# Two-branch transformer step on one core: token copies moved to DMA, rotary halves in their own banks, VectorE's dependent steps interleaved, all engine orders changed

**Profiler page.** One profiled execution on the slowest core, in us unless ns is written; L12 is line 12 of the kernel. 1 busy time (PEld: TensorE's weight loads), 2 busy tenths in 40 slices (PEclk: granted clock), 3 DMA queues, 4 the chain that ended last, 5 costly groups with the idle time before them and its releaser, 6 DMA issues.

```text
span 1834.7 us, 46707 instructions
## 1 busy us (share of the span) xinstructions
PE 1724.7 (94%) x19280; PEld 1015.4 (55%) x19280; DVE 1550.4 (85%) x3401; ACT 1091.1 (59%) x1936; POOL 1154.4 (63%) x543
## 2 busy tenths in 40 slices
PE   3899999999999999999999999999999999999986
PEld 1556555555555555556555555555555555555553
DVE  5989899989999888999897899998797797797752
ACT  1657557566576475665655657656566576576561
POOL 2776677666766766767666676685475575565540
PEclk8899999999999999999999999999999999999987
DMA  4000001000001000000100000100000010000001
GB/s 112 2 2 2 2 2 47 2 16 2 2 2 47 1 17 2 2 2 2 47 2 16 1 2 2 47 2 17 1 2 2 3 46 4 11 2 1 2 2 46
DMA packets 23059, 23.98 MB, mean 13 GB/s; under 512 B 2080, under 2 KB 20160, under 8 KB 22080
## 3 DMA queue, kind: packets, MB, share of 16 engines
q1 hardware_dynamic: 22848, 20.99, 4.0%
HBM read 19.93 MB, written 1.05 MB: 11 GB/s over the span
## 4 chain that ended last, share of the span: by engine, by line
PE 83%; DVE 11%; issue 3%; ACT 1%; DMA 1%; POOL 1%; POOLq 0%; DVEq 0%; SPq 0%; ACTq 0%
PE banks L485 18%; PE banks L382 17%; PE banks L470 12%; PE banks L409 7%; PE banks L522 7%; PE banks L439 7%; PE banks L455 4%; PE banks L534 4%; PE banks L395 2%; DVE oraw L941 2%; PE banks L433 1%; DVE ss L978 1%; DVE sm L1003 1%; DVE negm L1001 1%; DVE st L863 1%
## 5 line engine op out<-in xcount | busy, mean ns | idle before, releaser
L1189 POOL TENSOR_TENSOR rot<-rot,ny 128x1024 f32<-128x1024 f32 x192 | 365.3, 1903 | 298.5 <-DVE ny L858 288.2
L1179 POOL TENSOR_TENSOR rot<-rot,ms 128x1024 f32<-128x1024 f32 x192 | 453.8, 2363 | 65.2 <-DVE ms L968 65.2
L382 PE MATMUL banks<-wqk,xsa 128*128 128x512 f32 x768 | 409.3, 626 | 20.1 <-DMA wqk<-in_wqkv 13.3
L485 PE MATMUL banks<-yT,mh 128*128 128x512 f32 x768 | 351.0, 596 | 0.0
L963 DVE TENSOR_TENSOR rot<-banks,tab 128x512 f32<-128x512 f32 x384 | 260.0, 677 | 106.7 <-ACT sq L684 103.4
L729 ACT ACTIVATE yT<-banks 128x512 f32<-128x512 f32 x384 | 210.6, 594 | 182.1 <-PE banks L470 180.6
L1199 POOL TENSOR_TENSOR pn<-sm,rinv 128x1024 f32<-128x1024 f32 x96 | 182.7, 1903 | 210.7 <-DVE rinv L1015 210.7
L684 ACT ACTIVATE sq<-banks 128x512 f32<-128x512 f32 x384 | 229.3, 600 | 126.1 <-PE banks L382 126.1
L968 DVE TENSOR_TENSOR ms<-banks,tab 128x256 f32<-128x256 f32 x768 | 286.2, 414 | 0.0
L470 PE MATMUL banks<-pT,xd 64*128 64x256 f32 x1536 | 254.0, 411 | 4.6 <-issue 1.8
L409 PEld LDWEIGHTS banks<-consts,rot 128*128 128x128 f32 x1536 | 181.5, 142 | 111.9 <-issue 100.9
(11 more groups left out here) (105 smaller groups left out, 2100.6 us busy)
## 6 DMA issues: line engine op xcount, KB each, us to landing
wqk<-in_wqkv SPq DMA_DIRECT2D x6, 1024.0 KB, 5.1
wv_s<-in_wvt SPq DMA_DIRECT2D x6, 512.0 KB, 6.5
wo_s<-in_wo SPq DMA_DIRECT2D x6, 512.0 KB, 7.7
w_s<-in_w SPq DMA_DIRECT2D x6, 341.0 KB, 3.0
w_s<-in_w SPq DMA_DIRECT2D x6, 192.0 KB, 3.0
out<-rot SPq DMA_DIRECT2D x4, 256.0 KB, 2.5
qk_vec<-in_qks SPq DMA_DIRECT2D x6, 128.0 KB, 4.3
tab_base<-in_ftab SPq DMA_DIRECT2D x1, 512.0 KB, 3.4
```

Of the source, the lines that this page charges most:

```text
L382: mm(ps[:, PROJ_BANK[i], :], xsa[:, c:c + P], wqk[:, n * 512:(n + 1) * 512], start=True, stop=True).then_inc(S["qk_full"], 1)
L485: last = mm(ps[:, 7, :], mh[:, e, p, :], yT[:, e, p, :], start=(n == 0), stop=(n == 2 * PAIRS - 1))
L1179: g.tensor_tensor(rot[:, off % 2, heads, :], rot[:, off % 2, heads, :], ms[:, off % 2, heads, :], ALU.add).then_inc(S["join_done"], 1)
L1189: g.tensor_tensor(rot[:, off % 2, heads, :], rot[:, off % 2, heads, :], ny[:, off % 2, heads].unsqueeze(2).to_broadcast([P, H, E]), ALU.mu ...
```

**Old kernel.**

| what | value |
|---|---|
| time, median of 3 runs (lowest to highest) | 1825.93 us (1825.11 to 1830.78) |
| the profiled execution: its own time, its span | 1836.49 us, 1834.7 us |
| mean granted TensorE clock, share of full | 0.976 |
| busy PE, DVE, ACT, POOL | 1724.7, 1550.4, 1091.1, 1154.4 us |
| busy in 420 to 700 us: PE, DVE, ACT, POOL | 272.4, 252.1, 176.8, 193.4 of 280 us |
| busy in 0 to 70 us: PE, DVE | 33.7, 48.7 of 70 us |
| busy in 1540 to 1834 us: PE, DVE | 267.6, 199.7 of 294 us |
| chain that ended last, share of the span | PE 83%, DVE 11%, issue 3% |

**Reference program.**

```python
# 4 sequences of 512 tokens, width 128; xn = layernorm(x)
# branch A: one attention over the 16 heads of each token (head size 8), with a latent of 32
# branch B: DEPTH=6 layers, 16 heads of 64, windows of 32 tokens
for i in range(DEPTH):
    # shift_tokens: the upper 64 features come from the token before
    q, k, v = split(shift_tokens(x) @ Wqkv[i])
    q = l2norm(q) * q_scale; k = l2norm(k) * k_scale
    q = q*cos*scale + rotate_half(q)*sin*scale         # rotary, k with 1/scale
    k = k*cos*inv + rotate_half(k)*sin*inv
    sim = q @ [k of the window before, k of this window].T * 8, masked
    x = softmax(sim) @ v @ Wo[i] + x
    xn = layernorm(shift_tokens(x)) * g + b
    a, gate = split(xn @ W1[i] + b1[i]);  x = (a * gelu(gate)) @ W2[i] + b2[i] + x
return x0 + branchA(xn0) + branchB(xn0)
```

**Change tried.**

- Token copies: 4 transposes per unit put the shifted tokens into one bank, one ScalarE copy brings them to `x_tok`, and 10 DMAs per unit lay them out in `x_win` for both halves of the partitions. The 18 transposes, six copies and the padding of `xsa` are gone.
- Rotary: the columns of the q and k weights are laid out on the host so that one bank holds the first (or second) halves of all 16 heads. Each bank then takes two VectorE products of 512 elements per partition, where it took one of 512 and two of 256. `ms` has one buffer in place of two.
- VectorE: each step that needs the result of the step before waits at its own start, no longer directly behind that step, and the calls of other tiles stand between the steps of a chain (the seven steps of the inverse square root, the maxima, the sums and inverses).
- The joint matrix is built inside the turn, in ring places of its own kind.
- The call lists of all engines and the ring's order are new; some calls move to another turn (projection of tile 5 is now three parts in the turn before, and the division of tile 3 is in its own turn).

```diff
-            def window_tokens(k, off, i0, i1):
-                for i in range(i0, i1):
-                    bank, full = ring_take(k, ("xd", off, i))
-                    for j in range(XD_USE):
-                        c = (XD_USE * i + j) * W
-                        last = tr(bank[:, j * P:(j + 1) * P], xsa[:, c:c + P], ident)
-                    last.then_inc(full, 1)
+            def token_major(k, off):
+                bank, full = ring_take(k, ("xt", off, 0))
+                for t in range(TILES):
+                    last = tr(bank[:, t * P:(t + 1) * P], xsa[:, t * P:(t + 1) * P], ident)
+                last.then_inc(full, 1)
...
+            def move_tokens(k, off):                      # SyncE
+                ring_emptied(sp, k, "y", off * TILES - 1, 2, 3)
+                ring_emptied(sp, k, "xt", off, 0)
+                for r in range(0, P, 2 * W):
+                    sp.dma_start(x_win[r:r + W, 1:TILES, 0, :], x_tok[P - W:P, 0:TILES - 1, :]).then_inc(S["x_moved"], 16)
+                    sp.dma_start(x_win[r + W:r + 2 * W, :, 0, :], x_tok[0:W, :, :]).then_inc(S["x_moved"], 16)
+                    for i in range(1, WT):
+                        sp.dma_start(x_win[r:r + 2 * W, :, i, :], x_tok[W * (i - 1):W * (i + 1), :, :]).then_inc(S["x_moved"], 16)
...
             def rotate(k, off, n):
-                src = ps[:, PROJ_BANK[t * 4 + n], :].rearrange("p (h e) -> p h e", e=E)
-                nc.vector.tensor_tensor(rot[:, t % 2, heads, :], src,
-                                        tab[:, 2 * s, t, :].unsqueeze(1).to_broadcast([P, 8, E]), ALU.mult)
-                wait(dve, S["join_done"], (g - 2) * 2 + s + 1 if not isinstance(g, int) or g > 1 else 0)
-                for half in range(2):
-                    o, i = half * E // 2, (1 - half) * E // 2
-                    last = nc.vector.tensor_tensor(ms[:, t % 2, heads, o:o + E // 2], src[:, :, i:i + E // 2],
-                                                   tab[:, 2 * s + 1, t, o:o + E // 2].unsqueeze(1).to_broadcast([P, 8, E // 2]),
-                                                   ALU.mult)
-                last.then_inc(S["prod_ready"], 1)
+                src = ps[:, (g * 4 + n) % 3, :].rearrange("p (h e) -> p h e", e=E // 2)
+                nc.vector.tensor_tensor(rot[:, t % 2, heads, here:here + E // 2], src, table(0, here), ALU.mult)
+                wait(dve, S["join_done"], (g - 1) * 2 + s + 1)
+                nc.vector.tensor_tensor(ms[:, heads, there:there + E // 2], src, table(1, there), ALU.mult).then_inc(S["prod_ready"], 1)
...
-            def norms(k, off):
-                step = Steps(S["norm_chain"], g * TILE_STEPS)
-                dve.wait_ge(S["ss_ready"], g * 2 + 2)
-                step.done(nc.vector.tensor_scalar(ss[:, :], ss[:, :], 1e-24, None, ALU.max))
-                wait(dve, S["rot_ready"], (g - 1) * 2 if not isinstance(g, int) or g else 0)
-                rsqrt(step, ny[:, off % 2, :], ss[:, :], 2 * H)
+            def norms(k, off, i0, i1):
+                for i in range(i0, i1):
+                    wait(dve, S["norm_chain"], g * TILE_STEPS + i)
+                    if i == 0:
+                        dve.wait_ge(S["ss_ready"], g * 2 + 2)
+                        ins = nc.vector.tensor_scalar(ss[:, :], ss[:, :], 1e-24, None, ALU.max)
+                    else:
+                        if i == RSQRT_STEPS:
+                            wait(dve, S["rot_ready"], (g - 1) * 2)
+                        ins = rsqrt_step(i - 1, ny[:, off % 2, :], ss[:, :], nt)
+                    ins.then_inc(S["norm_chain"], 1)
...
             def turn(k):                                  # TensorE, first part
                 weigh_tokens(k, -2, 0, 2)
-                proj(k, 1, 1, 3)
+                proj(k, 1, 3, 4)
                 weigh_tokens(k, -2, 2, 4)
-                to_features(k, 0, 0, 1)
                 latent(k)
-                proj(k, 1, 3, 4)
-                to_features(k, 0, 1, 3)
+                proj(k, 2, 0, 1)
+                to_features(k, 0, 2, 4)
                 attention_qkv(k)
...
             def turn(k):                                  # VectorE, first part
-                rotate(k, 1, 0)
-                sum_probs(k, -1)
-                rotate(k, 1, 1)
+                rotate(k, 1, 3)
                 squared_norms(k, 1, 0)
-                rotate(k, 1, 2)
                 attention_bias(k)
+                attention_turn(k)
                 attention_rotate(k)
                 squared_norms(k, 1, 1)
-                rotate(k, 1, 3)
-                rotate(k, 2, 0)
+                score_maxima(k, 0)
                 shift_scores(k, 0)
-                norms(k, 1)
+                norms(k, 1, 0, 1)
                 attention_scores(k)
...
-        "wqkv": a["ffn_Wqkv"],
+        "wqks": a["ffn_Wqkv"][:, :, 0:2 * INNER].reshape(L, D, 2, H, 2, E // 2).transpose(0, 1, 2, 4, 3, 5).reshape(L, D, 2 * INNER),
```

More of the change, by code:

```diff
@@ L52 @@
 A_BOUT, A_BDOWN, A_END = 0, 1, 2
[L54 to L58, removed]
-RING = (
[L64 to L71, removed]
+MOVES = 10
+RING = (
+    [("y", -2, i) for i in range(0, 4)] + [("t", 0, i) for i in range(2, 4)] + [("p", -1, 0)] + [("xt", 0, 0)] + [("p", -1, 1)]
+    + [("y", -1, i) for i in range(0, 4)] + [("t", 1, i) for i in range(0, 4)] + [("m", 0, i) for i in range(0, 4)]
+    + [("t", 2, 0)] + [("ln", -1, 0)] + [("t", 2, 1)] + [("p", 0, i) for i in range(0, 2)] + [("t", 2, i) for i in range(2, 4)]
+    + [("y", 0, i) for i in range(0, 4)] + [("p", 1, i) for i in range(0, 2)] + [("xn", -1, 0)]
+    + [("y", 1, i) for i in range(0, 2)] + [("gate", -1, i) for i in range(1, 3)] + [("val", -1, 1)] + [("t", 3, 0)]
+    + [("val", -1, 2)] + [("t", 3, i) for i in range(1, 4)] + [("y", 1, i) for i in range(2, 4)]
+    + [("p", 2, i) for i in range(0, 2)] + [("t", 4, i) for i in range(0, 2)]
 )
 RINGS = 3
[L74 to L80, removed]
+assert len(set(RING)) == len(RING)
 TILE_KEYS = ("t", "p", "y")
@@ L85, with __init__, key, there @@
 class Turn:
-    def __init__(self, v, prev, here, nxt, at=None, builds=0):
-        self.v, self.units, self.at, self.builds = v, (prev, here, nxt), at, builds
+    def __init__(self, v):
+        self.v = v
+        self.at = v - 1 if 1 <= v <= B * TILES else None
     def unit(self, off):
-        return self.units[off + 1]
+        u = self.v + off
+        return (u // B, u % B) if 0 <= u < UNITS else None
     def tile(self, off):
-        return self.units[off // TILES + 1]
+        return self.unit(off // TILES)
     def count(self, off):
         return self.v * TILES + off
[L100 to L110, removed]
+    def key(self, kind, off, part):
+        return kind, (self.count(off) if kind in TILE_KEYS else self.v + off), part
+    def there(self, kind, off, part):
+        unit = self.unit(off // TILES if kind in TILE_KEYS else off)
+        return unit is not None and (kind != "m" or unit[1] == 0)
+RING_PLACE = {}
+for _v in range(-1, UNITS + 1):
+    for _key in RING:
+        if Turn(_v).there(*_key):
+            RING_PLACE[Turn(_v).key(*_key)] = len(RING_PLACE)
 RSQRT_STEPS = 7
@@ L219, in wait, with ring_place, ring_wait @@
         def wait(eng, semaphore, count):
-            if not (isinstance(count, int) and count <= 0):
+            if count > 0:
                 eng.wait_ge(semaphore, count)
[L224 to L239, removed]
+        def ring_place(k, key):
+            n = RING_PLACE[k.key(*key)]
+            return n % RINGS, n // RINGS
+        def ring_wait(eng, k, emptied, taken=()):
+            needed = [(r, n + 1) for r, n in (ring_place(k, key) for key in emptied if k.there(*key))]
+            needed += [ring_place(k, key) for key in taken]
             for bank in range(RINGS):
[L241 to L244, removed]
+                wait(eng, ring_free[bank], max((n for r, n in needed if r == bank), default=0))
         def ring_take(k, key, *emptied):
-            ring_wait(nc.tensor, k, emptied, key)
-            r = ring_place(k, *key)[0]
+            ring_wait(nc.tensor, k, emptied, [key])
+            r = ring_place(k, key)[0]
             return ps[:, 3 + r, :], ring_full[r]
         def ring_read(eng, k, key):
-            r, n, base = ring_place(k, *key)
-            eng.wait_ge(ring_full[r], base + (n + 1))
+            r, n = ring_place(k, key)
+            eng.wait_ge(ring_full[r], n + 1)
             return ps[:, 3 + r, :], ring_free[r]
@@ L260, in ring_emptied, with run_turns @@
             ring_wait(eng, k, [(kind, off, part) for part in parts])
[L262 to L266, removed]
         def scores_read(eng, n):
-            eng.wait_ge(S["sc_used"], min(n, UNITS * TILES) if isinstance(n, int) else n)
-        def run_turns(eng, turn, build):
-            unit = lambda v: (v // B, v % B) if 0 <= v < UNITS else None
+            eng.wait_ge(S["sc_used"], min(n, UNITS * TILES))
+        def run_turns(turn):
             for v in range(-1, UNITS + 1):
```

(72 more changed lines are left out.)

436 lines of the change are left out of this document (243 added, 193 removed).

**Predicted.** The prediction took TensorE to bound the middle of the run, with VectorE close behind. Transposes (45 us) and shorter waits (25 us) summed to 70 us, giving 1756 us, range 1715 to 1795 us.

**After the run.** New time over old: 0.9448, so faster.

| | before | after |
|---|---|---|
| time, median | 1825.52 us | 1725.76 us (1721.85 to 1727.1) |
| ratio to before, 95% interval | | 0.9448 (0.942 to 0.9477) |
| one turn, mean of 15 turns (first to last of the 16 head transposes) | 73.68 us | 68.80 us |
| busy PE, DVE, ACT, POOL | 1724.7, 1550.4, 1091.1, 1154.4 us | 1624.1, 1503.6, 1050.1, 1154.1 us |

The kernel became 5.5% faster, 100 us. The two profiled executions are 111 us apart (1834.7 against 1723.6 us), since that of before took 11 us longer than the median. 15 turns in the middle account for 73 us of these, the turns behind them for 35, the start for 3.

What follows compares the result with a forecast made beforehand.

Steps and rivals of the forecast that it cites:

- TensorE bounds the middle of the run: Middle of the run: TensorE busy 272 of 280 us, VectorE close behind at 252; a turn takes 71.5 us.
- 336 fewer transposes give 45 us, all on the path: Token copying on TensorE: 432 transposes become 96, at 0.11 to 0.16 us each; 37 to 54 us, taken as 45.
- VectorE loses 58 us of rotary products: Rotary on VectorE: a bank falls from 1505 to about 1354 ns, 58 us over 384 banks, not on the path as such.
- Waits of all kinds give 25 us back: TensorE's non-busy time, about 110 us, some 60 at the ends, plus hidden stalls: shorter waits give 25 us.
- The strongest way to the other side: TensorE waits for VectorE or projection banks, one `ms` buffer: 2.5 us more per turn, 1841 us; slower by over 0.3% 0.05.
- The DMAs cost nothing: Token copies by DMA: they land long before the weighing needs them and cost nothing.

**Why the prediction held as a whole and missed in its terms.**

The prediction was 1756 us, with 45 us from fewer TensorE transposes and 25 from shorter waits. The time fell by 100 us to 1726, inside its range of 1715 to 1795. The direction and the bound on TensorE were right, two terms were not. They were off to opposite sides, the transposes 15 us too high and the waits 45 too low, so the sum came nearer than the larger of them; that part of it is luck.

**Main cause.** The new lists of calls brought most of it. With the token copies and the rotary products put back as they were, the changed kernel still took 0.9657 of the time before, 63 of the 100 us. The copies by DMA add 30 us to that, the rotary layout 8. In the trace these lists took 2.7 us out of a turn of 73.7, and only 0.5 of it is idle time. The largest part, 1.2 us, was inside the products that weigh the tokens: two of their eight groups a turn had their second half wait for a bank that ScalarE was still emptying, so that the halves did not run side by side. About 0.7 us, an estimate, are changes between products on 128 rows and on fewer, 21 a turn in place of 28. Moving eight transposes back to directly ahead of such products cost 30 us in the changed kernel. Putting VectorE's dependent steps back together cost 57 us there.

**TensorE bounds the middle of the run.** Right, in this sense: less work or fewer stalls there shortened the turn, while 18 us less busy time of VectorE in the kernel before changed nothing (0.9983, interval 0.996 to 1.0006). But it was bound with VectorE close behind. Each change that delayed VectorE in the changed kernel showed at once in TensorE's waits: with the chains together TensorE was idle for 4.52 us a turn against 1.48.

**336 fewer transposes give 45 us, all on the path.** The work was sized right, "all on the path" was not. With the copies alone changed, the transposes and their like took 1.86 us a turn less of TensorE's time, 45 us over 24 turns, but the kernel gained 28 us, and 30 under the new orders. 0.66 us a turn came back as idle time, since VectorE and GpSimd were not ready earlier: the wait ahead of the head transpose grew from 17.8 to 26.4 us and that of the rotary transposes for GpSimd from 4.0 to 15.9. And in 11 of 15 turns the granted clock fell to half for 3.4 us shortly behind that longer wait, some 12 us by estimate, where the kernel before had three such falls in 15 turns and the changed kernel none. "Nearly always full" did not mean that nothing else was close to being late.

**VectorE loses 58 us of rotary products.** Wrong by the way it was computed. Two short products of 414 ns mean were added, but they run into each other: 768 of them were busy 286.2 us, not 318. After, 384 longer ones are busy 261.9 us, 24 less. VectorE's whole busy time fell by 17 us for them in the changed kernel, and the time by 8.

**Waits of all kinds give 25 us back.** This is the term that failed by most. It was read off the idle time, some 110 us with 60 at the two ends. The prediction itself noted that stalls hide in the modelled matmul ends, and gave them no price of their own. In the kernel before two of eight weighing groups a turn took 1.71 and 1.63 us from start to next start, where the others took 1.07. These 1.2 us a turn are 29 us over 24 turns, an estimate from the trace of before alone, and could have been read from it. The changes between products on 128 and on fewer rows were not counted either. What the transposes leave of the 100 us is about 70, and that is what the term should have been.

**The chains taken apart** were reckoned only as something that narrows VectorE's lag. In the changed kernel they are needed: with the steps back together 57 us are lost. Two causes were told apart. With one chain of VectorE moved together ahead of branch A's scores the kernel lost 35 us, and its second step, a TENSOR_SCALAR, was busy 45.2 us against 17.7, because it started beside a GpSimd instruction and lasted to its end; that the scores start later behind it is in the 35 us too. With all chains together but that one clear of GpSimd, the loss was 21 us and that step was back at 17.3. The kernel before had its chains together, and this step was busy only 21.4 us there, so the collision is what an unbroken chain would cost at this place in the new lists, and not a gain over the kernel before. The chain's first step, a TENSOR_SCALAR too, is held in the kernel before and in the changed one alike (340 and 375 ns on average, where one that is not held takes some 180).

**The strongest way to the other side** was that one buffer of `ms` would tie VectorE to GpSimd's joins. It didn't: VectorE stood idle for 0.3 us ahead of the `ms` products in the whole run, and TensorE ahead of its projections for 1.5 us because of them, where it had been 5.8 (its weight loads, which run ahead of the products, waited 21.0 us for them in place of 11.5). The DMAs cost nothing that a wait shows; no wait of TensorE names them, and they land 2.0 to 4.0 us after issue.

**What stays open.** The 63 us of the orders were not split between the lists of the five engines; no run changed one engine's list alone. That the weighing groups and the changes of form are most of it is read from the trace, and no run put them back alone. Nor does a run show how much of the copies' missing 15 us is the clock. The two runs that moved single pieces are about places in the changed kernel, and their losses must not be added up to the 63.

**What to carry to other kernels.**

Price an in-order engine's stalls by the distance from one record's start to the next, group by group, and compare equal groups: where two of eight equal groups take longer, the difference is a wait, though the engine counts as busy. Put between a producer and its use on the same engine enough independent calls to cover the hop over the other engine, and ask the same of the bank that the next product writes: who empties it, and when. Do likewise for chains of short dependent steps. When work leaves the bounding engine and its neighbours are 90% busy, expect the gain to be cut (45 to 28 us here, and to 30 under the new lists).

**What the runs showed of the hardware.**

- A VectorE step of 32 elements per partition lasts 0.19 us. The next instruction starts 0.11 us behind its start if it is independent (801.97 to 802.08 us in the changed kernel) and 0.22 us if it waits for the result (802.41 to 802.63). The Trainium skill, VectorE: DVE Perf Modes, The DRAIN you can't avoid, has a semaphore between chained operations cost nothing extra, measured there on copies. These starts disagree for such short steps, and the measurement decides.
- A TENSOR_SCALAR from SBUF to SBUF, 32 elements per partition, that starts while GpSimd works lasts until the GpSimd instruction ends: 2.28 us in place of 0.17 with all chains together. In the kernel before 35 of 192 such steps were held so, and none ran inside a GpSimd instruction. The TENSOR_REDUCE of the squares, from SBUF too, keeps its 1.21 us, and 603 of the 768 `ms` products, which read a PSUM bank, ran inside one. By the Trainium skill, SBUF — State Buffer, 🔬 SBUF: two separate sides, VectorE in a two-port mode and GpSimd share a pair of ports that one of them holds for a whole instruction. The trace agrees, to within 0.05 us of the end of the GpSimd instruction.
- A projection (two records of 512 columns on 128 rows) takes 0.86 us between two products on 128 rows, 0.96 us with a 64-row product on one side and 1.05 us between two of them, so a change costs about 0.1 us. The changes between 128 rows and fewer fell from 28 to 19 a turn, which is 0.9 us a turn, an estimate. The Trainium skill, TensorEngine Tiling (Array Packing), Key Properties, says that changing the tiling mode drains TensorE, and the trace agrees (before; start, duration; the first projection stands between weighing products, the second between products on 128 rows):

```profile
185.44 1.14 PE L470 MATMUL banks<-pT,xd 64*128 64x256 f32 x8
186.51 1.13 PE L382 MATMUL banks<-wqk,xsa 128*128 128x512 f32 x2
187.56 1.14 PE L470 MATMUL banks<-pT,xd 64*128 64x256 f32 x8
...
203.15 1.02 PE L382 MATMUL banks<-wqk,xsa 128*128 128x512 f32 x2
204.01 2.74 PE L485 MATMUL banks<-yT,mh 128*128 128x512 f32 x6
```

- Two 64-row products that read different halves of the partitions run side by side: their records start 0.01 us apart, and a group of eight takes 1.07 us. If the second half waits for its bank, the group takes 1.63 us.
- With the copies alone changed, TensorE sat idle for 1.6 us ahead of the head transpose, and in 11 of 15 turns its granted clock fell from 1.00 to half for 3.4 us within the next 2 us. In the kernel before the idle time there was 1.1 us, and the clock fell at none of the 16 places.
